# Attention pass: two of seven classes of 0/1 rows made by compares on VectorE, five by squares on ScalarE

## What was changed

VectorE makes the 0/1 rows of classes 0 and 1 with one compare each (`key == lane`), behind its third pick of the round before. ScalarE squares classes 2 to 6, and its relu covers those five. The steps of a round on VectorE grow by two. TensorE waits for the compares, where it waited for the third pick, before its first group of a round. The queue that loads keys waits for the compares as well as for ScalarE.

```diff
+    OWN = 2
+    ONE_HOTS = THIRD_MADE + OWN
-    FOURTH_MADE = THIRD_MADE + 2
-    SCORED = THIRD_MADE + 9
+    FOURTH_MADE = ONE_HOTS + 2
+    SCORED = ONE_HOTS + 9
...
             def next_keys(h, i):
                 sp.wait_ge(lit.sem, lit.base + 2 * (2 * i + h) + 2)
+                sp.sem_inc(sig["rounds"].sem, 1)
+                sp.wait_ge(stepped, INIT + per * (2 * i + h - 1) + ONE_HOTS)
                 load_keys(h, 2 * i + h + 2)
...
             def light(h, n, half):
                 for first, end in PIECES[h][half]:
-                    for q in range(WIDE_CLASSES):
+                    for q in range(OWN, WIDE_CLASSES):
                         ins = nc.scalar.activation(one_lo[h][:, q, first * P:end * P], keys[h][:, first * P:end * P], ACT.Square, bias=sig["lane_bias"][:, q:q + 1], scale=2.0)
...
-                    at = one_lo[h][:, :, first * P:end * P]
+                    at = one_lo[h][:, OWN:WIDE_CLASSES, first * P:end * P]
                     ins = nc.scalar.activation(at, at, ACT.Relu, bias=sig["ones"][:, 0:1], scale=-1.0)
...
                     pe.wait_ge(lit.sem, lit.base + 2 * n + 1)
-                    for g, free in enumerate((THIRD_MADE, FOURTH_MADE)):
+                    for g, free in enumerate((ONE_HOTS, FOURTH_MADE)):
                         pe.wait_ge(stepped, INIT + per * (n - 1) + free)
                         multiply(h, g)
...
+            def one_hots(h, step):
+                for q in range(OWN):
+                    step(nc.vector.tensor_scalar(one_lo[h][:, q, :], keys[h][:], sig["lanes"][:, q:q + 1], None, ALU.is_equal))
...
+            dve.wait_ge(spread_keys[0], 16)
+            one_hots(0, lambda ins: ins.then_inc(stepped, 1))
             dve.wait_ge(staged, 1)
-            one_slots(0, lambda ins: ins.then_inc(stepped, per - 1))
+            one_slots(0, lambda ins: ins.then_inc(stepped, per - 1 - OWN))
...
                     pick(2)
                     assert done[0] == THIRD_MADE
-                    after()
+
+                    dve.wait_ge(spread_keys[1 - h], 16 * (i + 1 + h))
+                    one_hots(1 - h, step)
+                    assert done[0] == ONE_HOTS
+                    after(OWN)
                     gather(2)
                     pick(3)
```

## The computation

```python
row, col = edge_index
ef = edge_label @ trans_weight
node_feat = x[row] * x[col]
att = sigmoid(leaky_relu(node_feat @ attention_weight) + leaky_relu(ef @ edge_attention_weight))
wef, wnf, wsf = ef * att, x[col] * att, x[row] * att
# per row and per col: sum, mean and max of these over the edges of a node
```

## Baseline

| | before |
|---|---|
| median of 3 runs | 12755.85 us (12746.29 to 12768.04) |
| the profiled execution | 12763.68 us, its span 12761.9 us |
| VectorE (DVE) busy | 10535.7 us, 83% |
| TensorE (PE) busy | 9977.2 us, 78% |
| GpSimd (POOL) busy | 8654.5 us, 68% |
| ScalarE (ACT) busy | 7841.4 us, 61% |
| squares of the attention pass, ACT line 1365 | 934.6 us, 1729 instructions |
| relu of the attention pass, ACT line 1370 | 661.3 us, 247 instructions |

### Its profile

How to read it: one execution, slowest core, us unless ns; L and a number is a source line. 1 busy time by engine, 2 the same in 40 slices (tenths; PEclk the granted TensorE clock), 3 DMA queues, 4 the chain that set the end, 5 groups by cost and what they waited for, 6 DMA issues and landing times. The chain is left out here.

```text
span 12761.9 us, 226169 instructions
## 1 busy us (share of the span) xinstructions
PE 9977.2 (78%) x62855; PEld 8576.3 (67%) x62855; DVE 10535.7 (83%) x23111; ACT 7841.4 (61%) x18323; POOL 8654.5 (68%) x8809
## 2 busy tenths in 40 slices
PE   5666666777757888888886554996997999689996
PEld 4555555666646777777675112996996999678885
DVE  8888877888866888888887997896996988679887
ACT  3444434444428999999997332675775555267775
POOL 6777766777756777777777001776776777577776
PEclk8888878999979999999998665998998999799998
DMA  3333323434422333333333774221221222133332
GB/s 90 89 89 86 89 79 100 125 119 125 122 81 89 114 109 108 109 110 108 109 112 115 282 272 143 58 58 45 58 58 45 58 56 55 31 82 92 91 90 71
DMA packets 619925, 1250.21 MB, mean 98 GB/s; under 512 B 197409, under 2 KB 364262, under 8 KB 569282
## 3 DMA queue, kind: packets, MB, share of 16 engines
q1 hardware_dynamic: 322624, 930.23, 21.1%
q0 software_dynamic: 282912, 257.60, 11.2%
q10 hardware_dynamic: 14337, 61.82, 1.3%
HBM read 482.47 MB, written 768.08 MB: 98 GB/s over the span
## 5 line engine op out<-in xcount | busy, mean ns | idle before, releaser
L1060 PE MATMUL p_slots<-part,one_lo 128*128 128x208 f32 (+1 forms) x20384 | 2729.1, 296 | 179.4 <-ACT one_lo L1027 128.6
L1060 PEld LDWEIGHTS p_slots<-part,one_lo 128*128 128x128 f32 x20384 | 2690.3, 191 | 218.4 <-ACT one_lo L1027 129.5
L1006 POOL DMA_INDIRECT rows<-gcn_table,index x2156 | 2130.7, 988 | 801.1 <-issue 571.7
L1417 PE MATMUL a_p_slots<-att_part,a_one_lo 128*128 128x456 f32 x10976 | 2391.2, 379 | 256.1 <-DVE y L1478 171.0
L1417 PEld LDWEIGHTS a_p_slots<-att_part,a_one_lo 128*128 128x128 f32 x10976 | 2106.4, 193 | 613.8 <-DVE y L1478 302.5
L1328 POOL DMA_INDIRECT sent<-a_out_rows,a_place x1568 | 1588.2, 1013 | 506.6 <-issue 450.6
L624 PE MATMUL p_slots<-x_part,key_lo 128*128 128x448 f32 x6916 | 1656.7, 394 | 114.8 <-DVE scratch L753 78.4
L558 POOL DMA_INDIRECT msg<-x_rows,index x1372 | 1311.7, 956 | 506.2 <-issue 445.5
L558 POOL DMA_INDIRECT msg<-h_rows,index x1274 | 1237.0, 971 | 492.0 <-issue 383.4
L624 PEld LDWEIGHTS p_slots<-x_part,key_lo 128*128 128x128 f32 x6916 | 1383.2, 206 | 233.0 <-DVE scratch L753 95.5
L1887 PE MATMUL e_p_slots<-soft_part,e_one_lo 128*128 128x456 f32 x6174 | 1329.9, 373 | 153.3 <-DVE e_picked L1946 81.3
(11 more groups left out here) (484 smaller groups left out, 18867.2 us busy)
## 6 DMA issues: line engine op xcount, KB each, us to landing
running_dst<-a_run SPq DMA_DIRECT2D x98, 1600.0 KB
running_src<-s_run SPq DMA_DIRECT2D x98, 1600.0 KB
running<-run SPq DMA_DIRECT2D x98, 1032.0 KB
running<-run SPq DMA_DIRECT2D x98, 1024.0 KB
running<-y SPq DMA_DIRECT2D x98, 656.0 KB
s_rows<-sent ACTq DMA_DIRECT2D x98, 584.0 KB, 6.9
begun_x<-zeros SPq DMA_DIRECT2D x98, 512.0 KB
a_xdst<-begun_x SPq DMA_DIRECT2D x98, 512.0 KB
```

The costliest lines, as they stand in the source:

```text
L1006: pool.indirect_dma_start(out=rows[h][:, KS[h] + k, :], out_offset=None, in_=table, in_offset=offsets(index[h][:, k:k + 1])).then_inc(gath ...
L1060: ins = nc.tensor.matmul(to, one_lo[h][:, q, e:e + P], flat(part[:, q, :, :]), start=q == 0 and part_no == 0, stop=q == CLASSES - 1 and pa ...
L1417: ins = nc.tensor.matmul(to[:, k, 0:WIDE_COLUMNS], one_lo[h][:, q, e:e + P], part[:, q, :], start=q == 0 and part_no == 0, stop=q == WIDE_ ...
```

## Forecast, written ahead of the run

The prediction took GpSimd to set the pace in the attention pass. It added the hold and subtracted the earlier start: 12755.85 + 29 - 3 = 12782 us, range 12752 to 12806.

## Timing with the edit

The edit hardly moved the run time (+0.42%).

The changed kernel took 12815.77 us (median of 8 runs, 12803.05 to 12825.38), the kernel before 12760.7 us (median of 8 runs beside them): ratio 1.0042, 95% interval 1.0031 to 1.0053. It is 55 us slower.

The account below looks back on a forecast made before the run.

Parts of the forecast that it names:

- What bounds the pass: Attention pass: GpSimd sets the pace, its scatters, gathers and fixed issue time filling 1001.5 of 1000 us.
- ScalarE's relief: Attention pass: two of seven classes of squares and relu, 4.7 us a round off ScalarE, on which nothing setting the end waits.
- VectorE's added work: Attention pass: two compares of 128x1024, estimated at 1.34 us, absorbed by VectorE's 2.65 us a round of gather wait.
- The duration of the pair: Two compares of 128x1024 on VectorE: 1.34 us, estimated by size from a 128x1280 GCN pair of 1.67 us.
- The size of the hold: Gather beside the compares: 0.49 us late in one round; taken as 0.3 us a round over 98 rounds, +29 us.
- the phase will move: Gather against compares: the reservation with which 0.3 us a round was taken as an estimate after working out 0.49 us.
- The mechanism of the hold: Gather starting beside the compares: held until 0.12 us behind the end of the pair, ending at 5322.12 instead of 5321.63.
- the row of the GCN pass: GpSimd instruction beside the GCN compares: took 1.48 us against 0.95 in the attention pass, ending 0.12 us behind the pair.
- The earlier start: Start of the attention pass: first rows lit some us earlier, inside GpSimd's one wait of 29.2 us, -3 us.

Follow-up runs that it names:

- two classes, later: The changed kernel with three one-column memsets on VectorE ahead of its pair of compares: 12808.26 us, ratio 1.0027 to the kernel before.

## Looking back

### Why the direction was right and the size wrong

**Main cause.** GpSimd issues its 24 indirect DMAs of a round without a gap (1000.8 of 1000 us busy or issuing), so whatever lengthens one of them lengthens the round (31.41 us before, 32.00 with the change). In 85 of 88 rounds a GpSimd instruction, mostly the fourth gather, starts 0.1 us behind VectorE's first compare and takes 1.46 us instead of 0.95, and in the other three it is held as well. Compares in a form that also sums its result hold nothing, at the same place and although they take 1.27 instead of 0.74 us each: with them the kernel is 1.0009 (1.0000 to 1.0019) times the kernel before, where the change is 1.0042 (1.0031 to 1.0053). Of the 55 us, 0.0009 x 12761 = 11 are then left (0 to 24 by the interval), and about 44 are the hold.

**What bounds the pass.** The prediction took GpSimd for the engine that sets the pace, and that ScalarE's relief would bring nothing. That was right: ScalarE lost 422 us of work and the kernel got slower.

**VectorE's added work.** The prediction let it vanish in VectorE's wait for the gathers. Right: that wait even grew from 84.9 to 113.6 us in 1000, and the compares of 1.27 us, the longest that were tried, came with the smallest loss. The duration of the pair was put at 1.34 us; it was 1.40.

**The size of the hold.** Here the sum failed. The prediction worked out a hold of 0.49 us from one round, then wrote "the phase will move" and took 0.3 us a round. Measured were 0.49 to 0.52 us in 86 of 88 rounds, and 0.41 in the other two. With 0.49 the sum would have been 12755.85 + 48 - 3 = 12801 us. Of the 15 us up to the measured 12816, 5 are the kernel before, which took 12760.7 us beside it; the rest had no term in the sum (see "What is left").

The phase does not roam, and the trace of the kernel before already showed it: in all 90 rounds between 4000 and 6800 us a GpSimd instruction starts 0.02 to 0.08 us behind the end of the third pick, where the compares were to go. One round of that kernel, the one of the earlier trace rows, shows what sets this. Ahead of the pick and the gather of those rows stand (start us, duration us):

```profile
5318.35 1.21 DVE L1509 TENSOR_TENSOR y<-a_xdst,att_b 128x1024 f32<-128x1024 f32 x1
...
5319.20 1.18 POOL L1319 DMA_INDIRECT a_rows<-att_table,a_index  x1 [0.30 <-issue]
```

The gather of 5319.20 ends at 5320.38, 0.82 us behind the product of line 1509. A product of two SBUF tensors on VectorE (1.21 us) stands ahead of the third pick. It is nearly as long as GpSimd's beat of 0.95 + 0.30 = 1.25 us. In 56 of the 90 rounds the GpSimd instruction that ends behind it takes over 1.1 us, with the change in 69 of 88. In the round of the changed kernel shown above this gather ends 0.82 us behind the product's end, at 5315.20 + 0.82 = 5316.02. The next gather starts at 5316.33, and the compare, one pick of 1.10 us behind the product, at 5316.22. The two engines are lined up anew in each round: a GpSimd instruction ends 0.8 us behind the product's end in 86 of 88 rounds, and in 89 of 90 before the change. This alignment is read from the traces; the product was not moved in a run of its own.

**The mechanism of the hold.** The prediction had the gather wait for the end of the pair and finish 0.12 us later. That gave the right number by chance. In the row of the GCN pass (another layer of the same kernel) on which it rested, the first of the two compares ended at 8248.24 and the GpSimd instruction 0.91 us later: a hold by the first compare too, if not of quite the same size. In the attention pass the held gather ends 0.82 us behind the end of the one compare that it meets near its start: one compare alone costs as much as two (the gather 1.46 us in both, ratio 1.0048 against 1.0042), four cost no more (1.0032), and a longer single compare with two inputs costs twice as much (gather 1.92 us, ratio 1.0087). With its end put off by 0.1 us, a single compare lets the gather through (0.94 us, in 83 of 89 rounds), and the ratio falls from 1.0048 to 1.0014. Which forms hold is told by the runs form by form: a gather took 1.46 us beside the 0.74 us compare, 1.92 beside the compare with two SBUF inputs and 1.31 beside the product of two SBUF tensors (line 1519), but 0.94 beside the 1.27 us compare that also sums. Why these and not that one, no run shows.

**What is left.** Some 11 us remain with compares that hold nothing. In that run the third scatter of a round takes 1.219 us in the mean and the third gather 1.226, where before they took 0.971 and 1.057: the change shifts VectorE against GpSimd, and other products of two SBUF tensors meet more of GpSimd's starts, others fewer. Sorted by the VectorE instruction that ends 0.8 us ahead of them, GpSimd's lengthened instructions put the most of it at one product, that of the score with the gathered rows (line 1536): what they lose there, beyond 0.96 us each, goes from 0.13 us a round before the change to 0.27 with it and 0.26 with the compares that also sum. In the changed kernel a scatter that started 0.69 us behind the start of this product took 1.37 us. That the shift comes from ScalarE's shorter part was not tried by itself.

**The earlier start.** The prediction gave 3 us for it. GpSimd's wait for the first scores shrank from 29.2 to 27.5 us, 1.7 us.

### What to carry to other kernels

Where GpSimd issues indirect DMAs back to back and sets the pace, a VectorE instruction beside it can have a second price, which no wait of the profile names (0.49 to 0.52 us a round in 86 of 88 rounds here): look at the durations of GpSimd's instructions one by one, and at which VectorE instruction runs 0.1 to 0.2 us behind their start. Not all have it: the compares that also sum held nothing (0.94 us), nor did VectorE's reduces of 1.09 us (one input): of 318 GpSimd instructions beside which one ran 0.13 us behind their start, between 4000 and 6800 us of the kernel before, the longest took 0.99 us. Work that is moved to VectorE there should take a form that holds nothing, even if it is slower by itself, as long as VectorE has idle time. Here that only undoes the loss (1.0009): with GpSimd setting the pace, no form of the change gained anything. And these two engines, with a product of 1.21 us and a beat of 1.25 us, did not drift past each other at random: the gather started 0.1 us behind the compare in 85 of 88 rounds. A hold found in one round of such a pair should be priced as if it came in each, unless the trace shows otherwise. The trace before can show it: compare the two engines' starts over many rounds.

### What the runs showed of the hardware that I had not expected

- A compare that began 0.1 us ahead of a gather held it (1.46 us); one that began 0.65 us behind the gather's start did not (0.95 us, two classes, later). In the attention pass the held gather ended 0.80 to 0.86 us behind the end of the one compare it met (0.91 in the GCN row), with compares of 0.74, 0.81 and about 1.2 us alike. With four compares back to back it ended at 5317.43 and the block at 5318.59; only beside the compares with two inputs was it held through both, in 3 of 87 rounds (2.97 us).
- Tensor operations with two SBUF inputs held it as well: a gather took 1.92 us beside two compares of 2.35 us together, and 1.31 us beside the product of line 1519.
- A compare that also sums its result ran at 1.27 us for 128x1024, against 0.74 us without the sum, and held nothing: the gather beside it took 0.94 us.
- One tenth of a microsecond at the end of a compare, made by three one-column memsets, was worth 0.34% of the kernel (1.0048 to 1.0014); the fourth gather went from 1.399 to 0.947 us in the mean.
